# Cross-attention on one core: a chunk of the next tile's scores moved ahead of the transposes of the chunk before it

## The chip, the core and the metric

The kernel runs on one core of a Trainium2 chip. A core has five engines with instruction streams of their own: TensorE (PE) multiplies matrices into eight PSUM banks, VectorE (DVE) and ScalarE (ACT) read and write these banks, GpSimd (POOL) works on SBUF, and SyncE (SP) issues DMAs. They wait for one another by semaphores, and each runs its instructions in the order in which they are written. The metric is the device time of one execution in microseconds.

## What is computed

Eight batches of 100 queries attend to 1444 context rows with 16 heads; then come an output projection, a residual and a layer norm. Cut to what matters:

```python
qh = (q @ W_qs).reshape(B, Lq, 16, 64)
kh = (k @ W_ks).reshape(B, 1444, 16, 64)          # k and v are both the context
vh = (v @ W_vs).reshape(B, 1444, 16, 64)
attn = softmax(einsum('bqhd,bkhd->bhqk', qh, kh) / 8)
out = einsum('bhqk,bkhd->bqhd', attn, vh).reshape(B, Lq, 1024)
x = out @ fc_w + fc_b + q
return (x - mean(x)) * rsqrt(var(x) + 1e-5) * ln_g + ln_b
```

All is float32.

## The kernel before

The weights of query and key are merged for each head, and those of value and output too, so that the scores are taken straight against the context and the weighted sum straight of the context. For each batch there are 16 x 100 = 1600 rows of scores, in 13 tiles of 128 rows (the last has 64), against 1444 context rows in three chunks of 512, 512 and 420 (`CHUNKS`, `WIDTH`). For exactness most products are taken in three float32r matmuls, high by high, low by high and high by low.

The order is written out by hand on every engine. `body(b, kind)` runs the 13 steps of a batch. In step t TensorE makes the three score chunks of tile t+1 (`next_scores`, lines 698 to 700), transposes the three chunks of the softmax weights of tile t (`transpose_weights`, line 828, line 830 for the last slot), and takes some slots of the product of weights and context of the group of tiles before (`context_product`, lines 906 to 910). Then come side jobs: transposes of the next batch's context (line 706), queries of later batches, the output projection (line 917). The tiles are in four groups; the first tile of a group (0, 3, 6 and 9; in the first batch not tile 0) is transposed by DMA instead (`by_dma`), and TensorE does not transpose it.

The transposed chunks go to two PSUM banks in turn (`TBANKS = 2`), so each block of transposes waits until VectorE has read the block before the last:

```python
pe.wait_ge(wt_lo_done, turned(b, kind, k - TBANKS + 1 if k >= TBANKS
                              else -((before - 1 - k) % TBANKS)))
```

ScalarE copies the chunk from the bank into `wt_hi` (line 1044), and VectorE subtracts that copy from the bank into `wt_lo` (`low_half`, line 1217; line 1221 for the last slot of the third chunk), which counts `wt_lo_done` up. The score chunks go through five other banks in turn (`TURN`). Of each VectorE takes the maximum (`next_maximum`, line 1077), and after the third the tile's negative maximum (line 1081), upon which ScalarE makes the three exponentials of the tile (`exp_chunk`, line 949); ScalarE does so behind its three copies of the step. Between these VectorE has lower halves of the side jobs (as line 1105), the division by the row sums (`attend`, line 1117), and for DMA-transposed tiles two or four copies at the start of a step (`high_part`, line 1229).

Of the kernel before, what the change touches and what calls it, by code (L numbers as in the profile page):

```python
# [34 lines left out]
CHUNKS = 3  # L35
# [4 lines left out]
GROUPS = [range(0, 3), range(3, 6), range(6, 9), range(9, 13)]  # L40
# [19 lines left out]
LOOP, LAST = 4, 5  # L60
# [12 lines left out]
def cross_attention(nc, x, ctx, w_q, w_k, w_v, fc_w, fc_b, ln_g, ln_b, out):  # L73
# [4 lines left out]
    TILES = -(-ROWS // P)  # L78
# [31 lines left out]
        return P * GROUPS[g].start // Q  # L110

    NC = CHUNKS * TILES

    def by_dma(kind):
        return [group.start for group in GROUPS if kind or group.start]
# [98 lines left out]
    with ExitStack() as stack:  # L214
# [127 lines left out]
        def read_out(e, b):  # L342

            what, t, n = e
            if what == "s":
                return exp_done, b * NC + (CHUNKS * t + n + 1)
            if what == "Q":
# [86 lines left out]
        def _(sp):  # L434
# [39 lines left out]
            def load_queries(b, n, kind):  # L474


                if kind in (1, LOOP):
                    for stored in stored_to(0 if kind == 1 else 1, QG * n + QG - 1):
                        sp.wait_ge(*stored)
                sp.wait_ge(scores_ready, (b - 1) * NC + CHUNKS * (last_tile_of(n) + 1))  # L480
                part = slice(QB * n, QB * n + QB)
# [66 lines left out]
        def _(pool):  # L548
# [44 lines left out]
            def halve(b, n, t, p):  # L593


                last_chunk = (P * PS * (p + 1) - 1) // (CS * P)
                pool.wait_ge(exp_done, b * NC + (CHUNKS * t + last_chunk + 1))
                if n:
# [88 lines left out]
        def _(pe):  # L687
# [108 lines left out]
            def body(b, kind):  # L796
# [17 lines left out]
                def transpose_weights(t, c):  # L814
                    k = turn(kind, t, c)
                    dst = tbank[k % TBANKS]
                    pe.wait_ge(exp_done, b * NC + (CHUNKS * t + c + 1))
                    if first and k < TBANKS:
                        wait_for_bank(("t", t, c), b, kind)
                    else:  # L820
                        before = turns(0 if kind == 1 else 1)
                        pe.wait_ge(wt_lo_done, turned(b, kind, k - TBANKS + 1 if k >= TBANKS
                                                      else -((before - 1 - k) % TBANKS)))
                    for i in range(CS):
                        s = CS * c + i
                        r = rows(t) if i else P
                        if s < FULL:
                            done = pe.transpose(dst[:, i, 0:r], weights[0:r, t % 2, keys_of(s)], ident[0:r, 0:r])  # L828
                        else:
                            done = pe.transpose(dst[0:STACK, i, 0:r], weights[0:r, t % 2, P * FULL:P * FULL + STACK],  # L830
                                                ident[0:r, 0:r])
                    done.then_inc(wt_ready, 1)
# [47 lines left out]
                for t in range(TILES):  # L880
                    ahead = not (last and t == TILES - 1)
                    for c in range(CHUNKS):
                        if ahead:
                            next_scores(t, c)
                        elif c != 1:
                            if c == 0:
                                wait_for_bank(LAST_PROJ, b, kind)
                                pe.wait_ge(attended_done, b * NG + 2)
                            project_out(bank(LAST_PROJ, kind), *((0, 3) if c == 0 else (3, ready_heads(2))))
                        if t not in by_dma(kind):  # L890
                            transpose_weights(t, c)
                        if first and t < LATE_STEPS:
                            start(LATE[t, c])
                        if not ahead:
                            context_product(t, c)
                    if ahead:
                        context_product(t)
                    for what, n in sides(kind, t):
                        side(t, what, n)
# [174 lines left out]
        def _(dve):  # L1074
            def chunk_maximum(src, b, t, c):
                dve.wait_ge(scores_ready, b * NC + (CHUNKS * t + c + 1))
                dve.tensor_reduce(mx[:, t, c:c + 1], src[:, 0:WIDTH[c]], AX.X, ALU.max).then_inc(chunk_max, 1)  # L1077
# [117 lines left out]
            def body(b, kind):  # L1195
                first, last = kind == 0, kind == LAST
                for t in range(TILES):
                    g = group_of(t)
                    r = rows(t)
                    at = P * (t - GROUPS[g].start)  # L1200

                    def next_maximum(c):
                        if last and t == TILES - 1:
                            return
                        tile, bb = (0, b + 1) if t == TILES - 1 else (t + 1, b)
                        chunk_maximum(bank(("s", t + 1, c), kind), bb, tile, c)
                        if c == CHUNKS - 1:
                            tile_maximum(bb, tile)

                    def low_half(c):  # L1210
                        if t in by_dma(kind):
                            return
                        k = turn(kind, t, c)
                        n = len(full_slots(c))
                        part = slice(CS * c, CS * c + n)
                        dve.wait_ge(wt_hi_done, turned(b, kind, k + 1))
                        done = dve.tensor_tensor(wt_lo[g % 2][:, part, at:at + r], tbank[k % TBANKS][:, 0:n, 0:r],  # L1217
                                                 wt_hi[g % 2][:, part, at:at + r].bitcast(F32), ALU.subtract)
                        if n < CS:
                            both = wt_hi[g % 2][LOW, FULL, at:at + r]  # L1220
                            done = dve.tensor_tensor(both, tbank[k % TBANKS][LOW, n, 0:r], both.bitcast(F32),
                                                     ALU.subtract)
                        done.then_inc(wt_lo_done, 1)

                    def high_part(tile, p):

                        n, of = dma_tile(b, kind, tile), group_of(tile)
                        dve.wait_ge(joined_done, n * PARTS + (p + 1))
                        dve.tensor_scalar(wt_hi[of % 2][:, PS * p:PS * p + PS, 0:P], joined[p][:, :, :], 1.0, None,  # L1229
                                          ALU.mult).then_inc(dma_hi_done if p < 2 else dma_late_hi_done, 1)  # L1230

                    if t == GROUPS[g].start:
                        if first and g == 2:

                            dve.wait_ge(A_lo_done, 4)
                        if g > 1:
                            attend(b, g - 2)
                        elif not first:
                            attend(b - 1, g + NG - 2)


                    if t - 2 in by_dma(kind):
                        high_part(t - 2, 0)
                        high_part(t - 2, 1)
                    if t == TILES - 1:
                        high_part(GROUPS[g].start, 2)
                        high_part(GROUPS[g].start, 3)

                    next_maximum(0)
                    if t == PROJ_STEP + 2 and not first:  # L1250
                        variance(b - 1, b)
                    low_half(0)
                    next_maximum(1)
                    if first and t < LATE_STEPS:
                        start(LATE[t, 0])
                    next_maximum(2)
                    if t == GROUPS[g].start and (g or not first):
                        reciprocals(*((b, g - 1) if g else (b - 1, NG - 1)))
                    low_half(1)
                    if first and t < LATE_STEPS:  # L1260
                        start(LATE[t, 1])
                    step_before(b, t - 1, kind) if t else step_before(b - 1, TILES - 1, kind - 1) if kind == 1 else None
                    low_half(2)
                    if t - 3 in by_dma(kind):

                        n, there = dma_tile(b, kind, t - 3), group_of(t - 3)
                        dve.wait_ge(*high_done(n, PARTS - 1))
                        both = wt_hi[there % 2][LOW, FULL, 0:P]
                        dve.tensor_tensor(both, joined[PARTS - 1][LOW, PS - 1, :], both.bitcast(F32), ALU.subtract)\
                           .then_inc(dma_rest_done, 1)  # L1270
                    if first and t < LATE_STEPS:
                        start(LATE[t, CHUNKS - 1])
                    if last and t == TILES - 1:
                        reciprocals(b, g)
# [42 lines left out]
```

## Time and profile before

| | |
|---|---|
| three runs | 604.75, 604.98, 605.01 us (median 604.98) |
| profiled execution | 604.8 us, its span 603.0 us |
| PE, matmul | busy 589.5 us, 98% |
| VectorE | busy 475.6 us, 79% |
| ScalarE | busy 405.4 us, 67% |
| GpSimd | busy 409.6 us, 68% |

The span runs from the first to the last instruction of the program in the trace; the rest of the execution's time lies around it. Busy time is the union of an engine's instructions. Matmuls overlap in the pipeline, and their ends are modelled, so the times between their starts tell more than their durations.

### The profile page before, as it was taken

How to read it: one execution, taken by the hardware profiler on the slowest of the kernel's cores; microseconds unless marked ns; L12 is line 12 of the kernel's file. 1: busy time of each engine (PE TensorE's matmuls, PEld its weight loads, DVE VectorE, ACT ScalarE, POOL GpSimd, SP SyncE). 2: the span in 40 equal slices, each digit the busy share in tenths (PEclk: the TensorE clock that was granted, in tenths of full speed). 3: DMA queues.
4: the chain of work that ended last, by engine and by line, in shares of the span. 5: the costliest groups of instructions: out<-in, count | busy, mean ns of one | idle time of the engine just before them, and what ended most of it. 6: DMA issues, size and time to landing. Idle time of an engine off the chain costs nothing.

```text
span 603.0 us, 10894 instructions
## 1 busy us (share of the span) xinstructions
PE 589.5 (98%) x3498; PEld 520.7 (86%) x3498; DVE 475.6 (79%) x1044; ACT 405.4 (67%) x1082; POOL 409.6 (68%) x468
## 2 busy tenths in 40 slices
PE   8999999999999999999999999999999999999997
PEld 7788978999789898899878988798878988888886
DVE  4767987778977789768888688876897688887884
ACT  3767777667667677757766677665776577666771
POOL 5186555976688675875759766696658966696770
PEclk9999999999999999999999999999999999999999
DMA  6125677766447853688534334325423443221421
GB/s 186 43 54 132 127 149 150 183 176 128 101 98 141 181 121 82 97 150 185 125 64 98 119 92 86 77 71 139 86 68 82 103 124 90 58 70 43 63 67 46
DMA packets 152266, 64.19 MB, mean 106 GB/s; under 512 B 135494, under 2 KB 149522, under 8 KB 152210
## 3 DMA queue, kind: packets, MB, share of 16 engines
q1 hardware_dynamic: 151922, 62.51, 46.7%
q10 hardware_dynamic: 288, 0.98, 0.5%
q8 instruction: 29, 0.48, 0.4%
q14 instruction: 27, 0.22, 0.1%
HBM read 27.15 MB, written 11.93 MB: 65 GB/s over the span
## 4 chain that ended last, share of the span: by engine, by line
PE 71%; DVE 18%; ACT 6%; issue 2%; DMA 2%; POOL 1%; SPq 0%; DVEq 0%; ACTq 0%
PE tbank L828 11%; PE pv L906 8%; PE pv L908 8%; PE pv L907 8%; PE ring L698 8%; PE ring L699 7%; PE ring L700 7%; DVE mx L1077 6%; DVE wt_lo L1217 6%; PE ring L917 5%; ACT weights L949 3%; ACT wt_hi L1044 2%; DMA turned<-joined 2%; DVE wt_hi L1229 1%; PE ring L739 1%
## 5 line engine op out<-in xcount | busy, mean ns | idle before, releaser
L1077 DVE TENSOR_REDUCE mx<-ring 128x1 f32<-128x512 f32 (+1 forms) x309 | 192.8, 653 | 70.0 <-PE ring L700 68.5
L949 ACT ACTIVATE weights<-ring,neg_max 128x512 f32<-128x512 f32 (+1 forms) x309 | 200.5, 661 | 44.3 <-DVE neg_max L1081 43.4
L1044 ACT ACTIVATE wt_hi<-tbank 128x512 fp32r<-128x512 f32 (+1 forms) x219 | 126.2, 576 | 128.9 <-PE tbank L828 84.9
L612 POOL COPY joined<-turned 128x768 uint16<-128x768 uint16 x124 | 126.8, 1060 | 53.2 <-DMA turned<-joined 53.2
L1217 DVE TENSOR_TENSOR wt_lo<-tbank,wt_hi 128x512 fp32r<-128x512 f32 (+3 forms) x219 | 131.7, 613 | 28.7 <-ACT wt_hi L1044 28.5
L620 POOL TENSOR_TENSOR wt_lo<-joined,wt_hi 128x384 fp32r<-128x384 f32 x124 | 114.3, 943 | 47.9 <-DVE wt_hi L1229 34.2
L604 POOL COPY joined<-weights 128x768 uint16<-128x768 uint16 x124 | 100.3, 832 | 54.8 <-ACT weights L949 49.5
L698 PE MATMUL ring<-ctxT_hi,q_hi 128*128 128x512 f32 (+1 forms) x309 | 133.4, 432 | 0.3 <-ACT weights L949 0.3
L828 PEld LDWEIGHTS tbank<-ident,weights 128*128 128x128 f32 (+1 forms) x803 | 94.6, 140 | 41.8 <-issue 18.0
L828 PE MATMUL tbank<-ident,weights 128*128 128x128 f32 (+1 forms) x803 | 124.8, 271 | 4.3 <-DVE wt_lo L1217 3.7
L906 PE MATMUL pv<-wt_hi,ctx_hi 128*128 128x384 f32 (+1 forms) x341 | 124.0, 364 | 1.0 <-DVE attended L1117 1.0
L699 PE MATMUL ring<-ctxT_lo,q_hi 128*128 128x512 f32 (+1 forms) x309 | 118.0, 382 | 0.0
L908 PE MATMUL pv<-wt_lo,ctx_hi 128*128 128x384 f32 (+1 forms) x341 | 117.6, 345 | 0.0
L907 PE MATMUL pv<-wt_hi,ctx_lo 128*128 128x384 f32 (+1 forms) x341 | 117.5, 345 | 0.0
L700 PE MATMUL ring<-ctxT_hi,q_lo 128*128 128x512 f32 (+1 forms) x309 | 117.4, 380 | 0.0
L906 PEld LDWEIGHTS pv<-wt_hi,ctx_hi 128*128 128x128 f32 x341 | 64.1, 188 | 4.1 <-issue 2.2
L700 PEld LDWEIGHTS ring<-ctxT_hi,q_lo 128*128 128x128 f32 x309 | 58.0, 188 | 9.3
L907 PEld LDWEIGHTS pv<-wt_hi,ctx_lo 128*128 128x128 f32 x341 | 64.3, 189 | 1.1
L908 PEld LDWEIGHTS pv<-wt_lo,ctx_hi 128*128 128x128 f32 x341 | 64.0, 188 | 1.3
L698 PEld LDWEIGHTS ring<-ctxT_hi,q_hi 128*128 128x128 f32 x309 | 58.3, 189 | 7.5 <-ACT weights L949 1.6
L949 ACT ACTIVATION_READ_ACCUMULATOR weights<-ring,neg_max 128x1 f32 x309 | 62.5, 202 | 0.0
L699 PEld LDWEIGHTS ring<-ctxT_lo,q_hi 128*128 128x128 f32 x309 | 58.7, 190 | 2.7
(133 smaller groups left out, 605.4 us busy)
## 6 DMA issues: line engine op xcount, KB each, us to landing
q_hi<-q_store_hi SPq DMA_DIRECT2D x28, 200.0 KB, 2.5
q_lo<-q_store_lo SPq DMA_DIRECT2D x28, 200.0 KB, 2.6
ctx_in<-in_ctx_dram SPq DMA_DIRECT2D x7, 704.0 KB
recip_rows<-recip_line SPq DMA_DIRECT2D x24, 192.0 KB, 3.7
q_store_hi<-stage SPq DMA_DIRECT2D x16, 200.0 KB, 2.8
q_store_lo<-stage SPq DMA_DIRECT2D x16, 200.0 KB, 4.0
q_store_hi<-stage SPq DMA_DIRECT2D x16, 150.0 KB, 3.0
q_store_lo<-stage SPq DMA_DIRECT2D x16, 150.0 KB, 3.3
```

The lines of the kernel that those rows point to most:

```text
L612: pool.tensor_copy(words.rearrange("p (k h) -> p h k", h=2), source[:, :, :].rearrange("p (h s) r -> p h (s r)", h=2)).then_inc(joined_don ...
L698: pe.matmul(o, q_hi[:, lhs], ctxT_hi[:, parity, keys], start=True, stop=False)
L699: pe.matmul(o, q_hi[:, lhs], ctxT_lo[:, parity, keys], start=False, stop=False)
L700: pe.matmul(o, q_lo[:, lhs], ctxT_hi[:, parity, keys], start=False, stop=True).then_inc(scores_ready, 1)
L828: done = pe.transpose(dst[:, i, 0:r], weights[0:r, t % 2, keys_of(s)], ident[0:r, 0:r])
L906: pe.matmul(pv[:, 0:w], ctx_hi[:, s, :], hi, start=(s == 0), stop=False)
L907: pe.matmul(pv[:, 0:w], ctx_lo[:, s, :], hi, start=False, stop=False)
L908: done = pe.matmul(pv[:, 0:w], ctx_hi[:, s, :], lo, start=False, stop=False)
L949: done = act.activation(weights[:, t % 2, START[c]:START[c] + WIDTH[c]], src[:, 0:WIDTH[c]], ACT.Exp, bias=neg_max[:, t:t + 1], accum_out= ...
L1044: act.activation(wt_hi[g % 2][:, CS * c:CS * c + CS, at:at + r], tbank[k % TBANKS][:, :, 0:r], ACT.Copy).then_inc(wt_hi_done, 1)
L1077: dve.tensor_reduce(mx[:, t, c:c + 1], src[:, 0:WIDTH[c]], AX.X, ALU.max).then_inc(chunk_max, 1)
L1217: done = dve.tensor_tensor(wt_lo[g % 2][:, part, at:at + r], tbank[k % TBANKS][:, 0:n, 0:r], wt_hi[g % 2][:, part, at:at + r].bitcast(F32) ...
```

## The change

`scores_first` names the steps concerned: all but those of tiles 0 to 2 of the first batch and the last tile of the last batch. In these, TensorE transposes chunk c-1 behind the scores of chunk c, and the third chunk behind the loop. VectorE takes its first low half behind the second maximum instead of the first. The order on ScalarE, GpSimd and SyncE is the same.

```diff
--- before.py
+++ after.py
@@ -110,6 +110,10 @@
         return P * GROUPS[g].start // Q
 
     NC = CHUNKS * TILES
+
+    def scores_first(kind, t):
+
+        return not (kind == 0 and t < GROUPS[0].stop) and (kind, t) != (LAST, TILES - 1)
 
     def by_dma(kind):
         return [group.start for group in GROUPS if kind or group.start]
@@ -888,11 +892,17 @@
                                 pe.wait_ge(attended_done, b * NG + 2)
                             project_out(bank(LAST_PROJ, kind), *((0, 3) if c == 0 else (3, ready_heads(2))))
                         if t not in by_dma(kind):
-                            transpose_weights(t, c)
+                            if not scores_first(kind, t):
+                                transpose_weights(t, c)
+                            elif c:
+
+                                transpose_weights(t, c - 1)
                         if first and t < LATE_STEPS:
                             start(LATE[t, c])
                         if not ahead:
                             context_product(t, c)
+                    if scores_first(kind, t) and t not in by_dma(kind):
+                        transpose_weights(t, CHUNKS - 1)
                     if ahead:
                         context_product(t)
                     for what, n in sides(kind, t):
@@ -1249,8 +1259,11 @@
                     next_maximum(0)
                     if t == PROJ_STEP + 2 and not first:
                         variance(b - 1, b)
-                    low_half(0)
+                    if not scores_first(kind, t):
+                        low_half(0)
                     next_maximum(1)
+                    if scores_first(kind, t):
+                        low_half(0)
                     if first and t < LATE_STEPS:
                         start(LATE[t, 0])
                     next_maximum(2)
```

Line numbers after the change are 4 higher in the transposes, 10 to 13 higher behind them. On TensorE, in step 5 of the second batch, right behind the first score chunk (`ctxT` and `q` are the context and the queries; 128x512 and 128x420 are score chunks, 128x128 transposes), the order before is:

```order
L828 MATMUL tbank<-ident,weights 128x128 x4
L698 MATMUL ring<-ctxT_hi,q_hi 128x512
L699 MATMUL ring<-ctxT_lo,q_hi 128x512
L700 MATMUL ring<-ctxT_hi,q_lo 128x512
L828 MATMUL tbank<-ident,weights 128x128 x4
L698 MATMUL ring<-ctxT_hi,q_hi 128x420
L699 MATMUL ring<-ctxT_lo,q_hi 128x420
L700 MATMUL ring<-ctxT_hi,q_lo 128x420
L828 MATMUL tbank<-ident,weights 128x128 x3
L830 MATMUL tbank<-ident,weights 108x128
```

and after the change:

```order
L702 MATMUL ring<-ctxT_hi,q_hi 128x512
L703 MATMUL ring<-ctxT_lo,q_hi 128x512
L704 MATMUL ring<-ctxT_hi,q_lo 128x512
L832 MATMUL tbank<-ident,weights 128x128 x4
L702 MATMUL ring<-ctxT_hi,q_hi 128x420
L703 MATMUL ring<-ctxT_lo,q_hi 128x420
L704 MATMUL ring<-ctxT_hi,q_lo 128x420
L832 MATMUL tbank<-ident,weights 128x128 x7
L834 MATMUL tbank<-ident,weights 108x128
```

The second score chunk moved ahead of the first transpose block, the third ahead of the second, and the second and third transpose blocks stand side by side (4 + 4 transposes, printed as 7 and 1).

On VectorE, in the same step (`mx` is a chunk's maximum, `wt_lo` a low half), the order before is:

```order
L1077 TENSOR_REDUCE mx<-ring 128x1
L1217 TENSOR_TENSOR wt_lo<-tbank,wt_hi 128x4x128
L1077 TENSOR_REDUCE mx<-ring 128x1 x2
L1081 TENSOR_REDUCE neg_max<-mx 128x1
L1217 TENSOR_TENSOR wt_lo<-tbank,wt_hi 128x4x128
```

and after the change:

```order
L1087 TENSOR_REDUCE mx<-ring 128x1 x2
L1227 TENSOR_TENSOR wt_lo<-tbank,wt_hi 128x4x128
L1087 TENSOR_REDUCE mx<-ring 128x1
L1091 TENSOR_REDUCE neg_max<-mx 128x1
L1227 TENSOR_TENSOR wt_lo<-tbank,wt_hi 128x4x128
```

The first low half changed places with the second maximum.

## Rows read from the trace of the kernel before

**Rows 1.** The page, part 1: busy us, share of the span, instructions.
```profile
PE 589.5 (98%) x3498; PEld 520.7 (86%) x3498; DVE 475.6 (79%) x1044; ACT 405.4 (67%) x1082; POOL 409.6 (68%) x468
```

**Rows 2.** The page, part 2: granted TensorE clock, 40 slices.
```profile
PEclk9999999999999999999999999999999999999999
```

**Rows 3.** TensorE's waits: engine, tile, line waited for: us in total, times, longest.
```profile
PE tbank L828 <- DVE wt_lo L1217: 3.7, 13, 0.3
...
PE pv L906 <- DVE attended L1117: 1.0, 4, 0.3
```

**Rows 4.** Timeline, an ordinary tile (11): start us, us, engine, line, operation.
```profile
302.21 0.60 PE L828 MATMUL tbank<-ident,weights 128*128 128x128 f32 x4
...
302.41 0.69 DVE L1077 TENSOR_REDUCE mx<-ring 128x1 f32<-128x512 f32 x1
...
302.56 0.48 PE L698 MATMUL ring<-ctxT_hi,q_hi 128*128 128x512 f32 x1
...
302.84 0.60 ACT L1044 ACTIVATE wt_hi<-tbank 128x512 fp32r<-128x512 f32 x1 [0.23 <-PE tbank L828]
302.88 0.39 PE L699 MATMUL ring<-ctxT_lo,q_hi 128*128 128x512 f32 x1
...
303.48 0.69 DVE L1217 TENSOR_TENSOR wt_lo<-tbank,wt_hi 128x512 fp32r<-128x512 f32 x1 [0.38 <-ACT wt_hi L1044]
...
303.70 0.43 PE L698 MATMUL ring<-ctxT_hi,q_hi 128*128 128x420 f32 x1
...
304.36 0.49 PE L828 MATMUL tbank<-ident,weights 128*128 128x128 f32 x3
```

**Rows 5.** Timeline, tile 7 of the same batch.
```profile
280.69 0.60 PE L828 MATMUL tbank<-ident,weights 128*128 128x128 f32 x4
...
281.22 0.61 ACT L978 ACTIVATE ctxT_hi<-ring 128x512 fp32r<-128x512 f32 x1
...
281.70 0.62 ACT L1044 ACTIVATE wt_hi<-tbank 128x512 fp32r<-128x512 f32 x1
...
282.35 0.69 DVE L1217 TENSOR_TENSOR wt_lo<-tbank,wt_hi 128x512 fp32r<-128x512 f32 x1 [0.77 <-ACT wt_hi L1044]
...
283.19 0.52 PE L828 MATMUL tbank<-ident,weights 128*128 128x128 f32 x3 [0.21 <-DVE wt_lo L1217]
```

**Rows 6.** Timeline of TensorE, transposes of the context ahead of the loops.
```profile
9.37 1.04 PE L706 MATMUL ring<-ident,ctx_in 128*128 128x128 f32 x8
```

**Rows 7.** Timeline, tile 12, last of the batch.
```profile
305.86 0.39 PE L698 MATMUL ring<-ctxT_hi,q_hi 128*128 128x512 f32 x1
...
306.08 0.39 PE L699 MATMUL ring<-ctxT_lo,q_hi 128*128 128x512 f32 x1
...
306.54 0.60 PE L828 MATMUL tbank<-ident,weights 128*128 128x128 f32 x4
...
307.36 1.01 DVE L1229 TENSOR_SCALAR wt_hi<-joined 128x384 fp32r<-128x384 f32 x2
...
308.40 0.69 DVE L1077 TENSOR_REDUCE mx<-ring 128x1 f32<-128x512 f32 x1
...
309.01 0.41 DVE L1217 TENSOR_TENSOR wt_lo<-tbank,wt_hi 128x256 fp32r<-128x256 f32 x1
...
309.57 0.56 PE L828 MATMUL tbank<-ident,weights 128*128 128x128 f32 x3 [0.34 <-DVE wt_lo L1217]
```

**Rows 8.** Timeline, tile 10, the first PE tile of its group.
```profile
296.58 0.60 PE L828 MATMUL tbank<-ident,weights 128*128 128x128 f32 x4
...
297.27 0.60 ACT L1044 ACTIVATE wt_hi<-tbank 128x512 fp32r<-128x512 f32 x1 [0.21 <-PE tbank L828]
...
297.90 0.69 DVE L1217 TENSOR_TENSOR wt_lo<-tbank,wt_hi 128x512 fp32r<-128x512 f32 x1 [0.43 <-ACT wt_hi L1044]
...
298.74 0.52 PE L828 MATMUL tbank<-ident,weights 128*128 128x128 f32 x3
```

**Rows 9.** Windows: stretch, busy us (instructions) by engine, granted clock, DMA share, GB/s.
```profile
22.00:24.50 2.50, 1.52 (x12) 1.21 (x11) 1.75 (x4) 2.16 (x7) 0.00 (x0) 1.00 0.00 0
```

## The prediction, made before the changed kernel was run

> **Names.** In step t the tensor engine makes the three score chunks of tile t+1, called s0, s1, s2 here; it transposes the three weight chunks of tile t, T0, T1, T2; then it does that step's share of the context product. ScalarE copies each transposed chunk (hi0, hi1, hi2, line 1044), VectorE subtracts the copy (lo0, lo1, lo2, line 1217) and takes the maxima of the new score chunks (max0, max1, max2, line 1077).
>
> **What bounds the kernel now.** I read the busy times first. TensorE is busy for 98% of the span [rows 1], and its clock is granted in full in every slice [rows 2]. A busy PE may still be a pausing one, so the waits come next: the longest total that TensorE spends waiting on anyone is 3.7 us, 13 times, on lo (line 1217) before a transpose block, and the second is 1.0 us on line 1117 [rows 3]. So nearly all of the time is TensorE's own work, laid end to end, and the time after is the time before plus whatever pauses TensorE gets, minus those it loses. Nothing that happens earlier on VectorE, ScalarE, GpSimd or in a queue shortens that by more than these few microseconds.
>
> The place to read then is the one where the waits are: T2. There are two transpose banks, used in turn, so T2 writes the bank of T0 and must wait until lo0 has read it. In an ordinary tile [rows 4] T0 starts at 302.21, hi0 at 302.84 after T0's last matmul has drained, lo0 at 303.48 and ends at 304.17, which is 1.96 us after T0's start. T2 starts at 304.36, 2.15 us after T0, and had no wait. Where T2 did wait, it started 0.15 us after lo0's end: 282.35 + 0.69 = 283.04, T2 at 283.19 [rows 5]. So the loop T0, hi0, lo0, T2 needs 1.96 + 0.15 = 2.11 us, and TensorE's work between the two starts takes 2.15 us. The old order hides the loop with 0.04 us to spare.
>
> **What the change removes.** Between the starts of T0 and T2 there lay T0, s1, T1 and s2; now there lie T0, s2 and T1. s1 has gone in front of T0. From the rows of the same tile: T0 with the turn to scores takes 302.56 - 302.21 = 0.35, s2 takes 304.36 - 303.70 = 0.66. T1 is now followed by other transposes, and a run of eight transposes takes (1.04 - 0.27) / 7 = 0.11 each [rows 6], so T1 is 4 x 0.11 = 0.44. Together 1.45 us. The loop still needs 2.11. TensorE issues in order, and the product behind T2 does not pass it: **a pause of 0.66 us per tile, at T2**, which nothing on TensorE fills.
>
> As a difference that can be taken from rows: T0 comes later by one score chunk, 306.54 - 305.86 = 0.68 [rows 7], and T2 comes 2.11 after T0 instead of the measured interval. An ordinary tile costs 0.68 + 2.11 - 2.15 = 0.64 us. That this pause is the whole cost rests on what follows T2 keeping its distance from T2; the product, the side work and the next s0 are TensorE's own work in the same order, so I take that.
>
> **The tiles, by kind.** The new order applies to the tiles that TensorE transposes, except tiles 0 to 2 of the first batch and the very last tile: 7 in the first batch, 9 in each of six batches, 8 in the last, 69 in all.
> - Ordinary (second PE tile of a group), 31 tiles as in [rows 4]: 0.64 each, 19.8 us.
> - First PE tile of a group, 24 as in [rows 8]: hi0 starts 0.69 after T0, not 0.63, so lo0 ends 297.90 + 0.69 - 296.58 = 2.01 after T0 and the loop is 2.16; T2 came 2.16 after T0. Cost 0.68 + 2.16 - 2.16 = 0.68 each, 16.3 us.
> - Tile 7 of seven batches, as in [rows 5]: hi0 started only 1.01 after T0, since ScalarE was making a part of ctxT_hi until 281.83, and T2 came 2.50 after T0. T0 now comes 0.68 later and ScalarE's earlier work does not, so hi0 is free of that. Cost 0.68 + 2.16 - 2.50 = 0.34 each, 2.4 us.
> - Tile 12 of six batches [rows 7]: here VectorE is the late one, busy without a break from lo0 of tile 11 (303.48) to lo0 of tile 12 (309.01), 5.53 us. The edit takes one maximum (max1 of tile 11's step) out of that stretch and puts one (max1 of tile 12's) in, so 5.53 stays. T2 of tile 11 will follow its lo0 by 0.69 + 0.15 = 0.84 (now 0.88), T2 of tile 12 its lo0 by 0.56 as now. Cost 0.04 each, 0.2 us. The first batch's tile 12, with 64 rows and a shorter loop, is taken as 0.
>
> Sum: 19.8 + 16.3 + 2.4 + 0.2 = 38.7 us.
>
> **The edit on VectorE.** max1 goes ahead of lo0. In the new order s1 is finished when T0 starts, and lo0 can't start before 0.63 + 0.60 + 0.04 = 1.27 after T0's start. A maximum takes 0.61 from its start to the next instruction's [rows 7], and max0 started 0.2 after T0 before, at 302.41, while VectorE came out of other work [rows 4]. T0 is 0.68 later now, so max0 starts 0.48 ahead of T0 and max1 is done 0.8 behind it: the maximum costs nothing, lo0's wait for hi0 covers it. If that cover is gone, each 0.1 us of VectorE's lateness beyond 0.4 us is 0.1 us at T2. Left in the old order, lo0 would hold max1 back, which no one on TensorE waits for at once. max2, the tile's maximum and the exponentials move back together with T2 and keep their distance from it: hi2, which stands ahead of the exponentials on ScalarE, sets them as before.
>
> **Other queues.** No DMA is issued by a moved step; SP's and GpSimd's orders are as they were, and they work for chunks that now come further apart, so their waits shrink. s1 and s2 come one transpose block sooner than before (0.35 us), and they need the bank that an exponential has read; with T2 0.66 us later those have that much more room. TensorE's 1.0 us on line 1117 [rows 3] waits for VectorE and a DMA, both of which gain on TensorE: I take it as gone, with 0 as the other end.
>
> **Sum.** 38.7 - 1.0 = 37.7 us. The profiled execution took 604.8 us, of which the span is 603.0; the median of the runs is 604.98, so the two agree to 0.2. 604.98 + 37.7 = 642.7, **643 us**.
>
> **Rivals.**
> - *Faster, 595 us.* The first score matmul behind transposes takes 302.88 - 302.56 = 0.32 to the next one [rows 4], the same matmul behind a product 306.08 - 305.86 = 0.22 [rows 7]. Putting s0 and s1 side by side removes one such turn per tile: 69 x 0.10 = 6.9 us, and with T2's 3.7 us of waits gone 604.98 - 10.6 = 594. It decides if T2 finds its bank free, that is if lo0 can end within 1.45 us of T0. Against it: in [rows 4] hi0 alone ends 1.23 after T0 and lo0 takes 0.69. And the turn itself is no gain: the transpose ahead of scores takes only 0.35 - 3 x 0.11 = 0.02 until the scores start, where one ahead of a transpose takes 0.11, so the turn costs some 0.01 net, 0.7 us in all. Chance 0.03.
> - *No change, 604 to 606 us.* The pause would have to fall where TensorE waits anyway, but its waits are a few microseconds altogether [rows 3]. Chance 0.03.
> - *The pause is partly regained, 615 to 634 us.* If pieces of TensorE's present time are hidden pauses that the longer steps let vanish, a fifth to two thirds of the cost comes back. The waits shown don't allow it; short delays that the views don't count might. Chance 0.06.
> - *VectorE becomes late too, 648 to 652 us.* In the tiles where two copies (line 1229) stand ahead of max0, the 31 ordinary ones, max1 ahead of lo0 could push lo0 by 0.2 to 0.3 us: 6 to 9 us more. In [rows 4], which is such a tile, the margin is 0.4 us. Chance 0.07.
> - *The clock falls, near 700 us.* The pauses come every 6 us or so. If the granted clock dropped to the lower of its two levels (1.2 of 2.4 GHz) for a tenth of the span, that tenth's work would take twice as long, some 60 us more. Against it: from 22.0 to 24.5 us TensorE was busy for only 1.52 of 2.50 us, a smaller share than a step with its pause will have, and the clock stayed granted at 1.00 [rows 9]. Chance 0.02. The Trainium skill speaks for this rival: "TensorE: Matmul & The Clock Gate", section "A second HAM failure mode: psum-queue depth-cycling", tells of a kernel cycling through PSUM banks whose small pauses made the clock go back and forth between its levels; by that rule the time would be nearer this end, and the row above is against it.
>
> **How the numbers follow.** The forecast has 0.79: 638 to 648 us from its own bounds (0.04 or 0.05 us per tile on 55 tiles, 0 to 0.3 more on the 14 others). The range takes in the regained part's upper end and the late VectorE: 632 to 652. About 0.2% (1.2 us) is what a measurement of this kernel tells from no change. Slower by more: 0.79 + 0.06 + 0.07 + 0.02 = 0.94; faster 0.03; same 0.03.
>
> **What would show it.** In the profile after, TensorE's waits on lo at the transposes must rise from 3.7 to between 25 and 40 us, some 60 times (the view starts a wait at the modelled end of the matmul before it, 0.16 us behind the next possible start, so it shows 0.5 of each 0.66); a gap stands between T1 and T2, which now follow one another; T2 starts 0.15 us behind the end of lo0 in nearly every tile; VectorE, before lo0, waits for hi0 and not the other way about; the clock stays full. The prediction is wrong if T2 starts less than 2 us after T0 in an ordinary tile, if VectorE idles nowhere between max1 and lo0, or if the waits rise as said and the time does not.

## The result, and the profile after

| | before | after |
|---|---|---|
| median of the runs | 605.00 us | 640.17 us |
| profiled execution, span | 603.0 us | 638.2 us |
| PE, matmul, busy | 589.5 us, 98% | 594.3 us, 93% |
| VectorE, busy | 475.6 us | 483.6 us |

The ratio is 1.058, with a 95% interval of [1.0567, 1.0592]: the change costs 35.2 us. 643 was forecast, in a range of 632 to 652.

The page after, against [rows 1, 2]: TensorE's busy time is nearly the same, its share is not, and the clock is as it was.

```profile
PE 594.3 (93%) x3498; PEld 527.6 (83%) x3498; DVE 483.6 (76%) x1044; ACT 406.1 (64%) x1082; POOL 410.6 (64%) x468
...
PEclk9999999999999999999999999999999999999999
```

TensorE's waits after (us in total, times, longest), against [rows 3]:

```profile
PE tbank L832 <- DVE wt_lo L1227: 35.4, 68, 0.6
```

The waits for lo0 went from 3.7 us in 13 places to 35.4 us in 68. No wait of the product for the division (line 1117 before, 1127 now) is left in this view.

The timeline of tile 11 of the same batch, against [rows 4] (the lines are 4 to 10 higher now):

```profile
320.10 1.40 DVE L1087 TENSOR_REDUCE mx<-ring 128x1 f32<-128x512 f32 x2 [0.37 <-PE ring L704]
...
320.61 0.60 PE L832 MATMUL tbank<-ident,weights 128*128 128x128 f32 x4
...
320.96 0.44 PE L702 MATMUL ring<-ctxT_hi,q_hi 128*128 128x420 f32 x1
...
321.25 0.60 ACT L1054 ACTIVATE wt_hi<-tbank 128x512 fp32r<-128x512 f32 x1 [0.91 <-PE tbank L832]
...
321.63 0.60 PE L832 MATMUL tbank<-ident,weights 128*128 128x128 f32 x4
321.88 0.69 DVE L1227 TENSOR_TENSOR wt_lo<-tbank,wt_hi 128x512 fp32r<-128x512 f32 x1 [0.38 <-ACT wt_hi L1054]
...
322.71 0.52 PE L832 MATMUL tbank<-ident,weights 128*128 128x128 f32 x3 [0.48 <-DVE wt_lo L1227]
```

T0 starts at 320.61, hi0 0.64 behind it, lo0 at 321.88 (1.27 behind T0) and ends at 322.57; T2 starts at 322.71, 2.10 behind T0. T1 began at 321.63, and four transposes of 0.11 would have let T2 begin at 322.07: a pause of 0.64. VectorE, which makes both maxima ahead of lo0 (320.10, two), sat idle for 0.38 us before lo0 and waited for hi0.

The timeline of tile 7, against [rows 5]:

```profile
297.38 0.60 PE L832 MATMUL tbank<-ident,weights 128*128 128x128 f32 x4
...
298.07 0.60 ACT L1054 ACTIVATE wt_hi<-tbank 128x512 fp32r<-128x512 f32 x1 [0.84 <-PE tbank L832]
...
298.70 0.69 DVE L1227 TENSOR_TENSOR wt_lo<-tbank,wt_hi 128x512 fp32r<-128x512 f32 x1 [0.44 <-ACT wt_hi L1054]
...
299.54 0.52 PE L832 MATMUL tbank<-ident,weights 128*128 128x128 f32 x3 [0.54 <-DVE wt_lo L1227]
```

hi0 starts 0.69 behind T0, no longer 1.01, and T2 2.16 behind it, no longer 2.50.

The timeline of tile 12, against [rows 7]:

```profile
325.64 0.60 PE L832 MATMUL tbank<-ident,weights 128*128 128x128 f32 x4
...
326.21 1.29 DVE L1087 TENSOR_REDUCE mx<-ring 128x1 f32<-128x512 f32 x2
...
327.41 0.41 DVE L1227 TENSOR_TENSOR wt_lo<-tbank,wt_hi 128x256 fp32r<-128x256 f32 x1
...
327.97 0.57 PE L832 MATMUL tbank<-ident,weights 128*128 128x128 f32 x3 [0.53 <-DVE wt_lo L1227]
```

From T2 of tile 11 (322.71) to T2 of tile 12 (327.97) it is 5.26 us; before it was 309.57 - 304.36 = 5.21.

Where the 35.1 us between the two spans lie can be summed from the starts of TensorE's matmuls: for each matmul the time to the next one's start, grouped by what the two are. Only TensorE's issue is counted here, so nothing is counted twice.

| from, to | before us (count) | after us (count) | difference |
|---|---|---|---|
| transpose to transpose | 73.88 (657) | 128.47 (726) | +54.59 |
| scores to transposes, scores to the next scores chunk | 70.01 (280) | 63.35 (280) | -6.66 |
| first score matmul (512) to the second; transpose to scores | 63.43 (346) | 54.13 (277) | -9.30 |
| scores to product (the wait on line 1117) | 7.53 (31) | 5.92 (31) | -1.61 |
| all else | | | -1.88 |
| sum | | | +35.14 |

Of the 54.59 us, 69 x 0.109 = 7.5 is the normal spacing of the 69 pairs that are new (T1 to T2), and 47.1 is pause: 0.68 on average over the 69 tiles (one of them, tile 12 of the first batch, has next to none). That the view of waits shows 35.4 us, so near to the 35.2 lost, is chance: it shows 0.52 us of each pause, and the other rows of the table bring the 47.1 down to 35.1. These rows are what the kernel before spent in the same places: its waits at T2 (6.7), the turns from transposes to scores (9.3 less the 7.5, so 1.8), the division (1.6), and small delays (1.9).

### The profile page after: what moved, and what is told of

It reads as the page before. It is cut to its first block, busy times and chain, and to the rows that moved or that the text cites. A ratio compares the mean times of both kernels' runs of the same rounds, so it can differ in the third digit from the quotient of the medians.

```text
span 638.2 us, 10894 instructions
## 1 busy us (share of the span) xinstructions
PE 594.3 (93%) x3498; PEld 527.6 (83%) x3498; DVE 483.6 (76%) x1044; ACT 406.1 (64%) x1082; POOL 410.6 (64%) x468
## 4 chain that ended last, share of the span: by engine, by line
PE 76%; DVE 13%; ACT 7%; issue 2%; DMA 1%; ACTq 0%; SPq 0%; DVEq 0%
PE tbank L832 10%; PE pv L916 10%; PE pv L917 9%; PE pv L918 9%; PE ring L702 8%; DVE wt_lo L1227 8%; PE ring L703 8%; PE ring L704 8%; ACT wt_hi L1054 6%; PE ring L927 4%; DVE mx L1087 2%; PE ring L710 2%; PE tbank L834 1%; DVE wt_hi L1239 1%; PE pv L920 1%
## 5 line engine op out<-in xcount | busy, mean ns | idle before, releaser
L1087 DVE TENSOR_REDUCE mx<-ring 128x1 f32<-128x512 f32 (+1 forms) x309 | 198.3, 655 | 86.3 <-PE ring L704 85.5
L1227 DVE TENSOR_TENSOR wt_lo<-tbank,wt_hi 128x512 fp32r<-128x512 f32 (+3 forms) x219 | 134.3, 614 | 34.8 <-ACT wt_hi L1054 34.3
L832 PE MATMUL tbank<-ident,weights 128*128 128x128 f32 (+1 forms) x803 | 125.5, 272 | 35.8 <-DVE wt_lo L1227 35.4
L702 PE MATMUL ring<-ctxT_hi,q_hi 128*128 128x512 f32 (+1 forms) x309 | 126.9, 411 | 0.3 <-ACT weights L959 0.3
```

The costliest lines, as they stand in the source:

```text
L702: pe.matmul(o, q_hi[:, lhs], ctxT_hi[:, parity, keys], start=True, stop=False)
```

## The experiments

All times beside runs of the kernel before on the same chip, whose medians were 605.1 to 605.5 us.

**TensorE's order alone.** VectorE takes lo0 ahead of the second maximum again.

```diff
-                    if not scores_first(kind, t):
-                        low_half(0)
+                    low_half(0)
                     next_maximum(1)
-                    if scores_first(kind, t):
-                        low_half(0)
```

> The new order on TensorE alone; VectorE keeps its first low half (lo0) ahead of the second maximum. Theory (T2 waits for the loop T0, hi0, lo0, and lo0 starts when hi0 ends): lo0 starts at the same time as with the full change, 1.27 us behind T0, so 640 us, within 2 us; the maxima come later, which nothing on TensorE waits for. Rival (the maximum put ahead of lo0 is what holds T2): most of the 35 us go, 605 to 620 us.

Measured: 643.83 us, ratio 1.0638 [1.0622, 1.0654]. The pauses are all there, so the maximum ahead of lo0 is not what holds T2. But it is 3.7 us slower than the full change, and the 2 us of the expectation were too few. TensorE's waits in this run:

```profile
PE tbank L832 <- DVE wt_lo L1227: 33.9, 68, 0.6
...
PE pv L916 <- DVE attended L1127: 1.0, 4, 0.3
```

T2's waits are a little shorter than with the full change, and the wait for the division, which the full change had lost, is back as it was in [rows 3]. VectorE is later behind lo0 by one maximum, and some who wait for VectorE are on TensorE's path after all. Summed from the starts as in the table above, this run against the full change: scores to product 1.7 us longer, one score chunk to the next 1.1, product to side jobs 1.0, first score matmul to the second 0.8, and transpose to transpose, with T2's pauses, 1.5 us shorter.

**VectorE's order alone.** TensorE has the order of before.

```diff
                         if t not in by_dma(kind):
-                            if not scores_first(kind, t):
-                                transpose_weights(t, c)
-                            elif c:
-                                transpose_weights(t, c - 1)
+                            transpose_weights(t, c)
...
-                    if scores_first(kind, t) and t not in by_dma(kind):
-                        transpose_weights(t, CHUNKS - 1)
```

> VectorE's new order alone; TensorE keeps the old one, s0 T0 s1 T1 s2 T2. Theory (the loop through lo0 sets T2): the second maximum now stands ahead of lo0, and it needs s1, which ends 1.30 us behind T0's start; lo0 starts 1.33 + 0.61 = 1.94 behind T0 and not 1.27, T2 comes at 1.94 + 0.69 + 0.15 = 2.78 and not 2.15: 0.62 or 0.63 us on each of 55 tiles, 0.28 on seven, nothing on tile 12, 36 us, so 641 us, between 636 and 645. Rival (the order on TensorE is what costs, by side-by-side transposes or the clock): 605 to 607 us.

Measured: 639.94 us, ratio 1.0572 [1.0554, 1.059]. The timeline of tile 11:

```profile
320.28 0.60 PE L832 MATMUL tbank<-ident,weights 128*128 128x128 f32 x4
...
321.62 0.69 DVE L1081 TENSOR_REDUCE mx<-ring 128x1 f32<-128x512 f32 x1 [0.44 <-PE ring L704]
...
322.23 0.68 DVE L1221 TENSOR_TENSOR wt_lo<-tbank,wt_hi 128x512 fp32r<-128x512 f32 x1
...
323.05 0.41 PE L832 MATMUL tbank<-ident,weights 128*128 128x128 f32 x2 [0.46 <-DVE wt_lo L1221]
```

s1 stands behind T0 here, so the second maximum starts 1.34 us behind T0 and not before, lo0 1.95 and T2 2.77 behind T0, where 2.78 was worked out. TensorE's order is untouched and the loss is the same size: what counts is when lo0 ends against T2. The wait for the division is not in this run's list of waits. Each half of the edit alone costs as much as both; together they don't add, since in the new order the maximum waits in lo0's shadow.

**No wait for the bank.** The full change, T2 waiting for hi0 only. lo0 must then not read the bank, and subtracts the copy from itself, so the low part of these chunks is left out.

```diff
+                        if scores_first(kind, t) and c == CHUNKS - 1:
+                            pe.wait_ge(wt_hi_done, turned(b, kind, k - TBANKS + 1))
+                        else:
                             pe.wait_ge(wt_lo_done, ...)
...
+                        high = wt_hi[g % 2][:, part, at:at + r].bitcast(F32)
+                        here = high if c == 0 and scores_first(kind, t) else tbank[k % TBANKS][:, 0:n, 0:r]
-                        done = dve.tensor_tensor(wt_lo[...], tbank[k % TBANKS][:, 0:n, 0:r], ...
+                        done = dve.tensor_tensor(wt_lo[...], here, ...
```

> The full change, but lo0 does not read the bank: it subtracts the copy from itself in SBUF (the low part of every first chunk is left out), and T2 waits for hi0 only. Orders and instruction counts are as with the change. Theory: T2 needs 0.63 + 0.60 + about 0.15 = 1.38 to 1.44 us from T0's start and TensorE's work between them is 1.45, so the pauses go, and with them the 3.7 us that the kernel before waited there: 596 to 603 us. Rival (something else in the new order costs): 630 to 640 us.

Measured: 607.44 us, ratio 1.004 [1.0027, 1.0053]. From 640.17 us, 33 of the 35 us are gone, so they were this wait; but the time is over the expected range by 4.4 us. TensorE's waits in this run, and VectorE's lo0 in the view of groups of instructions (count | busy us, mean ns | idle before):

```profile
PE pv L919 <- DVE attended L1130: 3.4, 6, 1.1
PE ring L702 <- DVE ctxT_lo L1118: 2.9, 6, 0.6
```

```profile
L1232 DVE TENSOR_TENSOR wt_lo<-wt_hi 128x512 fp32r<-128x512 f32 x62 | 72.2, 1164 | 17.0 <-ACT wt_hi L1057 16.6
```

lo0 took 1.16 us on average from SBUF, against 0.69 from the bank (the last section shows when it was slow), and made VectorE late for the division and for the context's low halves.

**The same with a lighter lo0**, the copy times zero, with one operand in SBUF:

```diff
-                        done = dve.tensor_tensor(wt_lo[...], here, ...
+                        if c == 0 and scores_first(kind, t):
+                            dve.tensor_scalar(wt_lo[...], wt_hi[...].bitcast(F32), 0.0, None, ALU.mult).then_inc(wt_lo_done, 1)
+                            return
```

> The full change with T2 waiting for hi0 only, as in the earlier run without the bank's wait, but lo0 is now a product of the copy with zero, with one operand in SBUF, where two took 1.16 us each (the low part of every first chunk is left out again). Theory: T2 without pauses, and lo0 near 0.7 us, so that VectorE is not late for the division and the context's low halves (3.4 and 2.9 us of waits there): 597 to 603 us. Rival (the 2 us over before in the earlier run come from the new order, not from the slow lo0): 606 to 608 us again.

Measured: 600.53 us, ratio 0.9923 [0.9908, 0.9937]. lo0 came to 0.98 us on average and not to 0.7, and that was enough: the wait for the division fell from 3.4 to 1.6 us, the one of 2.9 us for the context's low halves left the list.

```profile
PE pv L919 <- DVE attended L1130: 1.6, 4, 0.5
```

```profile
L1231 DVE TENSOR_SCALAR wt_lo<-wt_hi 128x512 fp32r<-128x512 f32 x62 | 60.6, 977 | 19.5 <-ACT wt_hi L1057 19.5
```

So the 2 us over before came from the slow lo0 of that experiment, not from the new order.

**Only the third chunk ahead.** s0 T0 s1 s2 T1 T2, VectorE as before.

```diff
-                            if not scores_first(kind, t):
+                            if not scores_first(kind, t) or c == 0:
                                 transpose_weights(t, c)
-                            elif c:
-                                transpose_weights(t, c - 1)
+                            elif c == CHUNKS - 1:
+                                transpose_weights(t, 1)
```

> TensorE's order s0 T0 s1 s2 T1 T2: only the third score chunk moves ahead, T1 and T2 stand side by side as with the change; VectorE in the old order. Between T0 and T2 lie 0.35 + 0.78 + 0.66 + 0.44 = 2.23 us, over the loop's 2.11 to 2.17. Theory: no pause, 603 to 606 us, within 0.3% of before. Rival (one turn from transposes to scores less per tile is a gain): 598 us. Rival (two transpose blocks side by side cost): 640 us.

Measured: 605.2 us, ratio 1.0 [0.999, 1.0009]. T1 and T2 stand side by side and one turn less is made per tile, and neither costs or gains anything to be seen. The work between T0 and T2 was given as 2.23, which counted a turn of 0.08 twice: it is 0.35 + 0.78 + 0.58 + 0.44 = 2.15, as before the change, and so is the time.

**One and two slots of the product between T1 and T2.** The full change, with the pause filled.

```diff
+                    late = scores_first(kind, t) and t not in by_dma(kind)
-                    if scores_first(kind, t) and t not in by_dma(kind):
+                    if late:
+                        context_product(t, end=1)
                         transpose_weights(t, CHUNKS - 1)
                     if ahead:
-                        context_product(t)
+                        context_product(t, begin=1 if late else 0)
```

> The full change, but the first slot of the step's context product (three matmuls of 0.18 us) stands between T1 and T2. Theory (T2 waits for the loop of 2.11 to 2.17 us from T0): TensorE's work between T0 and T2 grows from 1.45 to 1.98, so a pause of 0.13 to 0.19 is left where 0.65 to 0.71 was: some 33 of the 35 us come back or more, since tiles 7 and 12 waited before too: 602 to 608 us. Rival (the time lies in the order of scores and transposes itself): 635 to 640 us.

> As the run with one slot, with two slots of the context product (1.06 us) between T1 and T2: work of 2.51 us, more than the loop. Theory: no pauses at T2, 597 to 603 us, if the third chunk's copy and the exponentials behind it, which now come 0.4 us later against the next tile's work than in the kernel before, still end in time; if ScalarE gets late by this, 603 to 608 us with waits for hi0's successor or for exponentials. Rival as with one slot: 635 us or more.

Measured: 609.21 us with one slot, ratio 1.0071 [1.0054, 1.0088], and 604.07 us with two, ratio 0.9982 [0.9973, 0.9992]. With one, 31 of the 35 us come back. The timeline of TensorE, tile 11:

```profile
305.34 0.60 PE L832 MATMUL tbank<-ident,weights 128*128 128x128 f32 x4
...
307.16 0.34 PE L920 MATMUL pv<-wt_lo,ctx_hi 128*128 128x384 f32 x1
307.45 0.52 PE L832 MATMUL tbank<-ident,weights 128*128 128x128 f32 x3
```

T2 is 2.11 behind T0, bound by the loop as before, and starts 0.29 behind the product's last matmul, where 0.18 is the spacing without a wait: 0.11 us of pause is left, 0.13 had been worked out. The expected 602 to 608 us was missed by 1.2 us. With two slots the view shows one wait for lo0 in the whole run, but TensorE waits elsewhere:

```profile
PE ring L702 <- ACT weights L961: 2.6, 4, 0.8
PE ring L702 <- DVE ctxT_lo L1117: 1.4, 6, 0.2
```

The tail of the tile (T2, hi2, then the exponentials) has come closer to the next tile's work, and the exponentials and the context's low halves are late at times. These are 4.0 us here, 1.3 us and nothing in the next run's list.

**The old order with T2 behind the first slot.** The kernel before, and this edit alone:

```diff
+                def third_late(t):
+                    return (kind or t >= GROUPS[1].start) and (kind, t) != (LAST, TILES - 1) and t not in by_dma(kind)
...
-                        if t not in by_dma(kind):
+                        if t not in by_dma(kind) and not (third_late(t) and c == CHUNKS - 1):
                             transpose_weights(t, c)
...
+                    if third_late(t):
+                        context_product(t, end=1)
+                        transpose_weights(t, CHUNKS - 1)
                     if ahead:
-                        context_product(t)
+                        context_product(t, begin=1 if third_late(t) else 0)
```

> The kernel before, s0 T0 s1 T1 s2, with the first slot of the context product ahead of T2; VectorE as before. Work between T0 and T2 is 2.68 us and not 2.15. Theory: the waits of 0.4 to 0.5 us at T2 of tiles 7 and 12 go too (13 times 0.2 to 0.3 us in the view of waits, 7 us by the starts), 598 to 602 us, unless the same time returns as waits for exponentials. Rival (those waits are covered by something else): 604 to 606 us.

> The kernel before with the first slot of the context product ahead of T2, once more, on the same chip as the run with the third chunk ahead, with more rounds: 598.5 to 600 us.

Measured: 599.09 us, ratio 0.9902 [0.9887, 0.9917], and on another occasion 599.77, ratio 0.9909 [0.9893, 0.9926]. It beats both kernels, by 1% and by 6.4%. TensorE's waits, the three longest:

```profile
PE ring L698 <- ACT weights L955: 1.3, 4, 0.3
PE pv L745 <- DVE zeros L1171: 1.1, 1, 1.1
PE ring L711 <- ACT A L1005: 1.0, 1, 1.0
```

No wait for lo0 is left, and none of the product for the division.

**Both: the third chunk ahead and T2 behind the first slot.**

```diff
-                        if t not in by_dma(kind) and not (third_late(t) and c == CHUNKS - 1):
-                            transpose_weights(t, c)
+                        if t not in by_dma(kind):
+                            if not third_late(t) or c == 0:
+                                transpose_weights(t, c)
+                            elif c == CHUNKS - 1:
+                                transpose_weights(t, 1)
```

> TensorE's order s0 T0 s1 s2 T1, first slot of the context product, T2: the run with the third chunk ahead and the run with the old order and a late T2 in one; VectorE as before. Work between T0 and T2 is 2.68 us, over the loop in every tile. Theory (a score chunk's place is worth nothing once T2 does not wait): 598 to 600.5 us, within 0.3% of the old order with a late T2 (599.1). Rival (having the third chunk's scores 0.35 us sooner brings the exponentials ahead and ends the waits for them, 1.9 us): 596.5 to 598 us. Other rival (the 5 us between the two-slot run and the old order with a late T2 lie in score chunks standing ahead of transposes): 602 to 605 us.

Measured: 598.97 us, ratio 0.9896 [0.9882, 0.9911], the same as 599.77 [0.9893, 0.9926] within their intervals. Once T2 does not wait, the place of the third score chunk is worth nothing that these runs can tell. So that chunk's place is not what makes the 5 us between the two-slot run and the old order with a late T2. The two-slot run also has the second score chunk ahead of T0 and VectorE's new order, which no run with a late T2 took apart; what the 5 us come from beyond the 2.7 us of waits above stays open.

## Why the prediction held, and where it did not

- **The place and the kind of the loss.** T2 waits for T0, hi0, lo0 and comes 2.10 to 2.17 us behind T0 in every full tile; 2.11 and 2.16 had been worked out. Taking the wait away brings the time back (600.5 us), filling it in part does so in part (609.2), and making lo0 late by another way, with TensorE's order untouched, costs the same (639.9). The cause is shown from three sides.
- **The sizes.** Ordinary and first tiles cost what was said: T0 to T2 takes 2.10 and 2.16. Tile 7 had 0.34 to lose in the batch that was shown; in others T2 had come up to 2.61 behind T0 before, and they lost less, 0.30 on average. Tile 12 lost 0.05 for 0.04. The sum was 37.7 us and is 35.2. The 2.5 us between them are small terms. From the last matmul of s0 to T2, the 69 tiles together cost 38.0 us for the 38.7 of the list, above all because four of the tiles counted as ordinary had been 0.1 to 0.2 us late before and so cost 0.47 each, not 0.64. The division gave back 1.6 and not 1.0 us, and small delays elsewhere that were taken as nothing gave back 1.2.
- **The step that failed is the one on VectorE's edit.** It said that with the old order lo0 would hold the second maximum back, "which no one on TensorE waits for at once", and that the waits on line 1117 would vanish because VectorE and the DMA gain on TensorE. With TensorE's order alone, where both gain just as much, these waits stay (1.0 us, 4 times) and the time is 3.7 us longer than with the full change; with VectorE's order alone they are gone. It is VectorE's edit that removes them: it brings all that VectorE does behind lo0 ahead by one maximum.
- **A row read too short.** The wait on line 1117 was called the second largest in [rows 3]. In the whole view two stand between the rows shown, 1.1 us on line 745 and 1.0 on line 711, each a single wait. They are nearly the same after (1.1 and 1.0), so the sum does not change.
- **The rivals.** The faster one decided on whether lo0 can end within 1.45 us of T0; it takes 1.96. Its gain of 0.10 per turn is not there: one turn less per tile left the time at 605.2 us. VectorE did not become late: it idled 0.38 us before lo0 in tile 11, and in the 62 full tiles lo0 starts 1.26 to 1.33 us behind T0. The clock stayed: the granted share is 0.998 over the run, at the higher of its two levels, with a pause of 0.6 to 0.7 us every few microseconds. The kernel that the Trainium skill tells of in "TensorE: Matmul & The Clock Gate", section "A second HAM failure mode: psum-queue depth-cycling", has its likeness here in the pauses, not in the clock.

## What to carry to other kernels

Where a busy engine hands a buffer round a loop through other engines, add up the loop once (here 0.63 + 0.60 + 0.69 and some 0.2 us between engines) and the work that stands between the two uses of the buffer; as far as this buffer goes, an order may move anything as long as the second is not less than the first. Work that has no part in the loop, here a slot of the product, is what to put between them: one such slot in the old order gave 1%, while bringing the third score chunk ahead gave nothing. An engine with slack may still sit on the path for part of what it does, so an edit to its order is priced by a run with that edit alone.

## What the runs showed of the hardware

A subtraction on VectorE of 128x512 with both operands in SBUF took 1.16 us on average, where the same one with an operand in PSUM took 0.69, and 3.72 us while GpSimd was at work on one operation behind the other. From the timelines of VectorE and of GpSimd in the run without the bank's wait, first a lo0 beside which GpSimd did nothing, then a slow one:

```profile
49.55 0.69 DVE L1232 TENSOR_TENSOR wt_lo<-wt_hi 128x512 fp32r<-128x512 f32 x1 [0.37 <-ACT wt_hi L1057]
...
263.82 3.72 DVE L1232 TENSOR_TENSOR wt_lo<-wt_hi 128x512 fp32r<-128x512 f32 x1 [0.43 <-ACT wt_hi L1057]
```

```profile
263.12 1.01 POOL L594 TENSOR_TENSOR ctx_lo<-ctx_in,ctx_hi 128x384 fp32r<-128x384 f32 x1
264.07 2.98 POOL L616 COPY joined<-turned 128x768 uint16<-128x768 uint16 x3
```

The slow lo0 starts at 263.82 and ends at 267.54, and GpSimd's operations cover 263.12 to 267.05. Of the 62 lo0 of this size, the six that GpSimd overlapped for less than 0.05 us took 0.69 us each, as long as one from the bank, and the slowest took 4.63; each that took over 0.71 had a GpSimd operation under way at its start. The 68 other low halves of this size, with one operand in PSUM, took 0.68 to 0.69 us, 21 of them with GpSimd at work for over nine tenths of the time. So it is not reading SBUF that was slow, but doing so beside GpSimd. The lighter lo0, with its one operand in SBUF, shows it too: 0.43 us in the eleven with less than 0.05 us of GpSimd beside them, up to 4.24 otherwise. The Trainium skill, "SBUF — State Buffer", section "Who interferes with whom", says that a VectorE instruction with two SBUF inputs contends with a GpSimd instruction that reads SBUF; the times of the subtraction agree with that, though no run here took GpSimd's work away.
